# Moving the attention output of each group from PSUM to SBUF on ScalarE, with six exponential buffers and a flatter projection schedule, in an eight-core adaLN transformer layer

**Trace summary.** The page is one execution under the profiler, slowest core; times in us unless marked ns, Lnnn a source line. Parts: engine busy times, 40 slices in busy tenths (PEclk is TensorE's granted clock), DMA queues, the critical chain, the costliest instruction groups (busy, mean ns, idle before and its releaser), DMA issues.

```text
span 1571.8 us, 29369 instructions; the slowest of 8 cores (1556.5 to 1571.8 us)
## 1 busy us (share of the span) xinstructions
PE 1398.9 (89%) x9702; PEld 955.1 (61%) x9702; DVE 1111.8 (71%) x1794; ACT 1022.5 (65%) x1322; POOL 379.9 (24%) x341
## 2 busy tenths in 40 slices
PE   0489899999999999999757996999999999999997
PEld 0354344434453354433346785888898888988886
DVE  5667787788766656678767776768686777777561
ACT  2348777787778877888925578756657474755451
POOL 7210000001256765541214452101010000101011
PEclk9689999999999999999979997999999999999998
DMA  8926655655254644456534544506042230405043
GB/s 275 294 65 198 201 162 183 212 208 204 97 165 155 174 161 148 148 163 221 186 111 128 169 144 149 168 2 188 2 121 69 65 125 27 163 2 162 2 146 110
DMA packets 88371, 222.82 MB, mean 142 GB/s; under 512 B 8480, under 2 KB 37408, under 8 KB 88224
## 3 DMA queue, kind: packets, MB, share of 16 engines
q1 hardware_dynamic: 86208, 214.60, 42.7%
q0 software_dynamic: 1728, 6.29, 2.3%
q10 hardware_dynamic: 288, 0.07, 0.0%
HBM read 206.24 MB, written 20.97 MB: 145 GB/s over the span
## 4 chain that ended last, share of the span: by engine, by line
PE 67%; DVE 13%; issue 6%; ACT 4%; DMA 4%; SPq 3%; POOL 3%; DVEq 0%; POOLq 0%; ACTq 0%
PE psS L710 13%; PE psS L719 13%; PE psV L740 12%; PE psV L636 10%; PE psS L620 9%; PE psP L583 3%; PE psP L599 3%; DVE Dt L1065 1%; DVE Dt L1071 1%; SPq L1496 1%; POOL stg L1421 1%; DMA stg<-wg 1%; SPq L1501 1%; DMA xin<-x 1%; ACT PT L929 1%
## 5 line engine op out<-in xcount | busy, mean ns | idle before, releaser
L929 ACT ACTIVATE PT<-psS 128x1024 bf16<-128x1024 f32 x512 | 508.1, 1027 | 145.5 <-PE psS L620 139.3
L620 PE MATMUL psS<-Qz,Kz 128*128 128x512 bf16 x1024 | 309.5, 385 | 28.6 <-ACT PT L929 21.3
L636 PE MATMUL psV<-PT,Vt 128*128 128x512 bf16 x1024 | 286.6, 382 | 16.4 <-DVE Rt L1075 16.2
L719 PE MATMUL psS<-hq,tu 128*128 128x256 bf16 x2048 | 249.0, 276 | 19.7 <-DVE gup L1268 19.7
L710 PE MATMUL psS<-hq,tg 128*128 128x256 bf16 x2048 | 248.5, 275 | 9.2 <-DVE hq L1169 9.2
L740 PE MATMUL psV<-gq,dt 128*128 128x256 bf16 x2048 | 235.2, 276 | 17.3 <-DMA dt<-td 12.4
L719 PEld LDWEIGHTS psS<-hq,tu 128*128 128x128 fp8e4 x2048 | 201.8, 99 | 46.7 <-issue 21.8
L740 PEld LDWEIGHTS psV<-gq,dt 128*128 128x128 fp8e4 x2048 | 202.5, 99 | 44.7 <-issue 19.4
L710 PEld LDWEIGHTS psS<-hq,tg 128*128 128x128 fp8e4 x2048 | 202.5, 99 | 35.2 <-issue 9.9
L620 PEld LDWEIGHTS psS<-Qz,Kz 128*128 128x128 bf16 x1024 | 92.3, 98 | 167.4 <-issue 96.8
L636 PEld LDWEIGHTS psV<-PT,Vt 128*128 128x128 bf16 x1024 | 99.4, 98 | 143.2 <-issue 28.8
(11 more groups left out here) (143 smaller groups left out, 1570.7 us busy)
## 6 DMA issues: line engine op xcount, KB each, us to landing
stg<-wg SPq DMA_DIRECT2D x64, 512.0 KB, 5.7
stg<-wu SPq DMA_DIRECT2D x64, 512.0 KB, 4.9
stg<-wd SPq DMA_DIRECT2D x64, 512.0 KB, 4.7
dt<-td SPq DMA_DIRECT2D x64, 512.0 KB, 4.6
wm<-wmodT SPq DMA_DIRECT2D x48, 512.0 KB, 9.2
xin<-x SPq DMA_DIRECT2D x16, 512.0 KB, 16.3
xr<-xT SPq DMA_DIRECT2D x32, 256.0 KB, 3.4
x2d<-xr SPq DMA_DIRECT2D x32, 256.0 KB, 2.0
```

The costliest lines, as they stand in the source:

```text
L620: ins = te.matmul(bankS(2 * b + hd), Kz[c % 2][hd][:, kt * 128:(kt + 1) * 128], Qz[g % 3][hd], start=True, stop=True)
L636: ins = te.matmul((psA, psD)[hd], Vt[c % 3][:, vo:vo + 128], PT[a % NPT][:, hd * 512:(hd + 1) * 512], start=(kt == 0), stop=(kt == 15))
L719: ins = te.matmul(bankS(2 + b)[:, o_ * 256:(o_ + 1) * 256], tu[:, w:w + 128], hq[g % 2][:, db * 256:(db + 1) * 256], start=(db == 0), stop ...
L929: se.activation(PT[s % NPT], psS[:, (s % 2) * 1024:(s % 2 + 1) * 1024], AF.Exp, scale=0.125).then_inc(act_exp, 1)
```

**Old kernel.**

- time, median of 3 runs: 1571.77 us (1569.33 to 1573.93)
- the profiled execution: time, span of its slowest core: 1573.53 us, 1571.8 us
- spans of the eight cores: 1556.5 to 1571.8 us
- mean granted TensorE clock of the cores: 0.964 to 0.979
- busy over the span: PE, DVE, ACT, POOL: 89%, 71%, 65%, 24%
- attention, 112 to 800 us of core 5: PE, DVE, ACT busy: 630, 503, 537 of 687 us

**Reference program.**

```python
x = z                                                    # (8, 2048, 1024)
mod = (silu(c) @ wmod).reshape(8, 6, 1, 1024)            # sa, ca, ga, sb, cb, gb
h = layernorm(x) * (1 + ca) + sa
qkv = einsum('bnd,ed->bne', h, W_qkv)                    # 16 heads of 64
A = softmax(q @ k.T / 8)
x = x + ga * (A @ v)
h = layernorm(x) * (1 + cb) + sb
# feed-forward, inner size 4096: weights ternary, activations 8 bit per row
gate, up = silu(bitlinear(h, w_gate)), bitlinear(h, w_up)
x = x + gb * bitlinear(gate * up, w_down)
```

**Change tried.**

- ScalarE copies the whole of `psV` (128x1024, f32) to a new SBUF tile `Av` in the slot of a group's last `weigh`, after that slot's exponential. The next group's first `weigh` waits for this copy (`av_out`) and no longer for the division (`div_done`). The division reads `Av`; it begins in the next slot, and the residual is added in the slot after.
- `Av` takes the place of two of the eight `PT` buffers; six are left.
- `weigh` number i of a group comes at step 4.3 + 0.92 i in place of 5.5 + 0.76 i, so the last one comes some two steps later and the pause before the next group's first is shorter.
- The projections waiting in the queue are divided by 15 - kt (12 - kt in steps 2, 3 and 4) in place of 11 - kt, and a projection bank may be taken again after 3 steps in place of 4.
- Weight preparation is no longer held back near a division.

```diff
--- before.py
+++ after.py
@@ -19,8 +19,8 @@
 EPS = 1e-5
 ROOT = float(127 << 22)
 TOP = 320.0
-BANK_GAP = 4
-NPT = 8
+BANK_GAP = 3
+NPT = 6
 LAST = 32 * 16
 ON_POOL = (1, 2, 3)
 ON_ACT = (range(8), range(8), range(8), (1, 3, 4, 5, 7))
@@ -122,7 +122,7 @@
         bg.append(("sum", 2, 0))
         bg.extend(("tern", 2, k) for k in range(32))
         later = deque()
-        rest, rest_end = deque(), [-9]
+        rest = deque()
         held = [False] * 4
         bgs = {"under": 0, "credit": 0, "ahead": 7, "n": 0}
 
@@ -143,10 +143,9 @@
             return True
 
         def tick(slot, step, start):
-            quiet = not rest and step > rest_end[0] + 1
             for _ in range(len(later)):
                 when, what, last = later.popleft()
-                if when <= step and quiet and part(slot, *what):
+                if when <= step and part(slot, *what):
                     bgs["under"] -= last
                 else:
                     later.append((when, what, last))
@@ -250,21 +249,20 @@
                 if kt == 0:
                     run(("g", s), 1e9)
                     queue_group(s // 64, s // 16 % 4)
-            while avs and (avs[0] // 16) * 16 + 5.5 + 0.76 * (avs[0] % 16) <= s and avs[0] <= s - 2:
+            while avs and (avs[0] // 16) * 16 + 4.3 + 0.92 * (avs[0] % 16) <= s and avs[0] <= s - 2:
                 a = avs.popleft()
                 self.av[slot].append(a)
                 if a % 16 == 15:
-                    rest.append(("divide", a // 16))
+                    rest.append(("divide", a // 16, s + 1))
             if s < LAST:
-                run(slot, st["due"] / max(1, 11 - kt))
-            if rest:
-                what, g = rest.popleft()
+                run(slot, st["due"] / max(1, (12 if kt in (2, 3, 4) else 15) - kt))
+            if rest and rest[0][2] <= s:
+                what, g, _ = rest.popleft()
                 self.rest[slot].append((what, g))
                 if what == "divide":
-                    rest.append(("add", g))
+                    rest.append(("add", g, s + 1))
                 else:
                     x2.add(g)
-                rest_end[0] = s
             if s >= 29 * 16 and 28 in x2 and not queue and st["cur"] is None:
                 if not began:
                     began = True
@@ -275,10 +273,10 @@
             tick(slot, s, 9 if s % 16 in ((0, 2, 4, 7, 9, 11, 13) if s < 470 else ()) else None)
             step += 1
         while rest:
-            what, g = rest.popleft()
+            what, g, _ = rest.popleft()
             self.rest[("end",)].append((what, g))
             if what == "divide":
-                rest.append(("add", g))
+                rest.append(("add", g, 0))
         while side:
             ln_stages(("end",))
 
@@ -413,6 +411,7 @@
           for i in range(3)]
     o = 145
     PT = [at("PT%d" % i, o + 2 * i, [128, 1024], BF16) for i in range(NPT)]
+    Av = at("Av", 157, [128, 1024], F32)
     o = 161
     wqk = [at("wqk%d" % i, o + 4 * i, [128, 2048], BF16) for i in range(2)]
     wv = at("wv", o + 8, [128, 2048], BF16)
@@ -507,6 +506,7 @@
     x_var, x_stat, turn_v, avec_done = sem("x_var"), sem("x_stat"), sem("turn_v"), sem("avec_done")
     mod_done, gav_done, gbv_done, vb_done = sem("mod_done"), sem("gav_done"), sem("gbv_done"), sem("vb_done")
     out = [sem("out%d" % i) for i in range(4)]
+    av_out = sem("av_out")
     km_done, div_done, x2_done = sem("km_done"), sem("div_done"), sem("x2_done")
     sum_done, scale_done = sem("sum_done"), sem("scale_done")
     ln_r, ln_max, lam_done, dg_done, hq_done = sem("ln_r"), sem("ln_max"), sem("lam_done"), sem("dg_done"), sem("hq_done")
@@ -626,7 +626,7 @@
             c = g // 4
             if kt == 0:
                 if g:
-                    pe.wait_ge(div_done, g)
+                    pe.wait_ge(av_out, g)
                 pe.wait_ge(out[2], plan.uses[2])
                 pe.wait_ge(out[3], plan.uses[3])
             pe.wait_ge(act_exp, a + 1)
@@ -728,7 +728,7 @@
                 n = 4 * g + dp
                 bank = (psA, psD)[dp % 2]
                 if n < 2:
-                    pe.wait_ge(div_done, 32)
+                    pe.wait_ge(av_out, 32)
                 else:
                     pe.wait_ge(v_ot, n - 1)
                 for k in range(2):
@@ -928,6 +928,11 @@
                     act.wait_ge(pe_av, s - NPT + 1)
                 se.activation(PT[s % NPT], psS[:, (s % 2) * 1024:(s % 2 + 1) * 1024], AF.Exp,
                               scale=0.125).then_inc(act_exp, 1)
+            for a in plan.av[slot]:
+                if a % 16 == 15:
+                    act.wait_ge(pe_av, a + 1)
+                    act.wait_ge(div_done, a // 16)
+                    se.activation(Av, psV, AF.Copy).then_inc(av_out, 1)
             squared(slot)
             between(slot)
         between(("end",))
@@ -1060,19 +1065,17 @@
                 if i1 == jobs[j].n:
                     take_out(j)
 
-        def finish(g):
-            dve.wait_ge(pe_av, 16 * g + 16)
-            then(ve.transpose(Dt[hi, :], psV[hi, :]))
+        def divide(g):
+            dve.wait_ge(av_out, g + 1)
+            then(ve.transpose(Dt[hi, :], Av[hi, :]))
             wait_own()
             then(ve.reciprocal(Dc[hi, :], Dt[hi, :].rearrange("p (j i) -> p j i", i=32)[:, :, 0]))
-
-        def divide(g):
             wait_own()
-            then(ve.transpose(Dt[hi, :].rearrange("p (j i) -> p j i", i=32),
+            then(ve.transpose(Dt[lo, :].rearrange("p (j i) -> p j i", i=32),
                               Dc[hi, :].unsqueeze(2).broadcast_to([64, 32, 32])))
             wait_own()
-            ve.tensor_tensor(Rt[lo, :], psA[lo, :], Dt[hi, 0:512], ALU.mult)
-            ve.tensor_tensor(Rt[hi, :], psD[lo, :], Dt[hi, 512:1024],
+            ve.tensor_tensor(Rt[lo, :], Av[lo, 0:512], Dt[lo, 0:512], ALU.mult)
+            ve.tensor_tensor(Rt[hi, :], Av[lo, 512:1024], Dt[lo, 512:1024],
                              ALU.mult).then_inc(div_done, 1)
 
         def add_residual(g):
@@ -1339,9 +1342,6 @@
             s = slot[1]
             if s < LAST:
                 taken_out(("g", s))
-            for a in plan.av[slot]:
-                if a % 16 == 15:
-                    finish(a // 16)
             taken_out(slot)
             for what, g in plan.rest[slot]:
                 (divide if what == "divide" else add_residual)(g)
```

**Forecast.** TensorE was taken to bound attention, ScalarE next. Gains of 14 + 9 us less charges of 1.5, 2 and 2 us made 17.5 us, all before the unchanged feed-forward part: 1554 us, range 1538 to 1570 us.

**After the run.** New time over old: 1.0499, so slower.

The changed kernel takes 1.0499 times the kernel before, 95% interval [1.0477, 1.052]: 1649 to 1653 us against 1574, some 79 us slower (the profiled executions span 1651.2 and 1571.8 us). In some executions the cores of one die ran at a lower clock and took 1760 us and more; they are left out of this ratio.

What follows compares the result with a forecast made beforehand.

Steps and rivals of the forecast that it cites:

- TensorE bounds attention, and only its idle time can be won: Attention, 112 to 800 us: TensorE is busy 630 of 687 us, so the change can only win what it idles.
- 14 of the 16.2 us of waiting for the division come back: Sums waiting on psV: a copy of about 1.03 us replaces the 4.5 us division, winning about 14 us.
- 9 of the 18.9 us of waiting for exponentials come back: TensorE's waits for ScalarE in attention: sums and projections spread more evenly win back 9 us.
- Bank waits grow by 1 or 2 us: TensorE's projection-bank waits, 5.7 us before: stay or grow 1 or 2 us from the shorter gap; charged 1.5 us.
- 2 us for copies that make ScalarE the bound: Groups without value projections: 32 copies, 33 us of ScalarE, where TensorE's work is about as long; charged 2 us.
- 2 us for the second norm: End of attention: last sums and second norm start two or three steps later, costing about 2 us.
- The strongest way to the other side: Each copy between exponentials stalls scores most of 1.03 us; with bank waits over 30 us, about 1580 us; slower 0.09.

**Why the prediction was wrong.**

**The main cause.** The kernel became 5.0% slower (1574 to 1650 us) because VectorE came late in emptying the projection banks (PSUM banks that TensorE fills with projections and can use again only when VectorE has copied them out): TensorE's waits for them in attention rose from 10.9 to 70.0 us, 59 of the 67 us by which its idle time grew. Behind such a pause TensorE could also run at half its clock for a while (3.6 us at a granted clock of 0.53 behind a pause of 3.35 us), and its matmuls in attention took 20.7 us longer. The change keeps the 4.5 us division in VectorE's in-order queue, moves it from step 1 to step 4 of a group, and puts weight preparation and more closely spaced bank uses around it. Against the changed kernel, cutting the division into three pieces in steps 4, 6 and 8 (the residual in step 9 in place of 5) gave 2.4% back, with 39.4 us of bank waits; keeping weight preparation away from the division, nothing else, gave 1.2%, with 61.1 us. With the old divisor of the projections, three steps between two uses of a bank cost 2.0% more than four (77.8 against 57.0 us of bank waits). In the runs that have the copy, time and bank waits go together: 36.5 to 47.4 us of them at 1.7 to 3.1% over the kernel before, 57.0 and 61.1 us at 3.8%, 70.0 at 5.0% and 77.8 at 5.9%. The Trainium skill, page "PSUM — Partial Sum Buffer", section "Engine vs sequencer instructions", says that the queues of ScalarE, VectorE and GpSimd are strictly first in, first out; the timelines agree, the casts of Kz at 246.22 us came behind the division and a reduction while TensorE stood still from 244.4 us.

How the 79 us part, by differences of ratios: the three schedule edits (divisor, steps between bank uses, weight preparation no longer held back) 1.9% (30 us), the later division 0.8% (13 us), the later sums 0.5% (8 us, inside the intervals), the copy 0.7% (11 us), six buffers with an earlier first sum 1.0% (16 us). The parts are one path of undoing, and another order could size them otherwise; six buffers and the sums' timing were not run apart.

**TensorE bounds attention, and only its idle time can be won.** That it is the bound is right, and it is what the loss shows too: its idle time is 67 of the 88 us that attention lost. But its busy time is not fixed: the same matmuls took 20.7 us longer, most likely by the lower clock.

**14 of the 16.2 us of waiting for the division come back.** Right by the trace: the sums wait 2.3 us for the copy. But this term was not a gain of the kernel. In the kernel before, while TensorE stood at the sums, VectorE finished the division and the take-out behind it; with the sums released, TensorE arrives at the next bank before VectorE does. With six buffers and early sums but without the copy, TensorE waited 47.5 us for the division and 2.1 us for banks; with the copy added, none for the division and 40.4 us for banks.

**9 of the 18.9 us of waiting for exponentials come back.** They did not: 21.3 us over all of attention became 19.5. In the kernel before with six buffers and flatter sums they were 13.0 us, and with the copy added 25.2. That this is because the copy stands between two exponentials is argued, not tested.

**Bank waits grow by 1 or 2 us.** This is the step that failed: they grew by 59 us. The short waits of before (0.8 us at the longest) were taken as slack. The runs show what kept them short: that TensorE itself stood and waited for the division (without the copy 2.1 us of bank waits, with it 40.4), that banks were used again after four steps and not three, that weight preparation kept away from the division, and, for a smaller part, that the division lay in step 1 and not in step 4 (40.4 against 47.4 us). All of this was in the diff. The prediction named the shorter gap between bank uses, gave it 1.5 us, and did not look at what stands behind the division in VectorE's queue.

**2 us for copies that make ScalarE the bound.** Mis-sized: added to the kernel with six buffers and early sums, the copy cost 11 us net (1.0103 to 1.0174), with the division starting some 1.7 us later in a typical group.

**2 us for the second norm.** Mis-sized: its maximum kept TensorE waiting 20.7 us in place of 7.7, because GpSimd's instructions for the norm had weight preparation between them; with weight preparation held back again, and nothing else changed, they ran in a row and the wait was 6.2 us.

**The strongest way to the other side** named stalls of the scores by the copy, with longer bank waits, at 1580 us. The direction was right and the weight was not: in the changed kernel the scores wait no longer for exponentials than before (19.5 and 21.3 us) and the sums wait 2.3 us for the copy; the banks are the loss, and it went to 1650 us.

**What to carry to other kernels.**

When a wait for a result is taken off the critical path, follow the engine that makes the result: what stands behind that work in its queue inherits the wait, so count the next buffers it must free and when TensorE wants them (here 16.2 us of waits for a division went, and 59 us of waits for banks came). A long instruction block on a shared in-order engine belongs in the steps where nothing behind it is due, or in pieces between the things that are; background work held back around it is part of the schedule and not a leftover. Look at the granted clock behind a pause of TensorE as well: behind the one of 3.35 us here, matmuls ran at half clock for 3.6 us, so the pause was paid twice.

**What the runs showed of the hardware.**

A pause of 3.35 us was followed by 3.6 us at a granted clock of 0.53. In attention of the changed kernel, with 67.3 us more of idle time than before, the mean granted clock was 0.95 in place of 0.98 and the same matmuls took 20.7 us longer. ScalarE's copy of 128x1024 f32 from PSUM to SBUF took 1.02 us, the price of the exponential, and VectorE's transposes of 64x1024 out of SBUF took 1.24 us, as out of PSUM (1.25): reading from SBUF made the division no cheaper (4.5 us in both kernels).
